# Attention layer: three small steps move from VectorE to GpSimd, the row maximum is chained, one more evacuation goes to VectorE

## The chip, the cores and the metric

The kernel runs on one core of one Trainium2 chip, in one launch. The metric is the device time of the program in microseconds (us); lower is better.

## What is computed

Two graph layers on x, 8 graphs of 2048 nodes with 128 features. Layer 0 is a masked softmax over four kinds of edges with a layer norm; the change does not touch it. Layer 1 is attention with four heads of 32 features under the 0/1 mask of the first graph's adjacency, then a residual and a layer norm:

```
def _L1_gnn_ref(x, adj, in_proj_w, in_proj_b, out_w, out_b):
    mask = jnp.where(adj[0] == 0, NEG, 0.0)
    q, k, v = heads(split(x @ in_proj_w.T + in_proj_b))
    scores = jnp.einsum('bhnd,bhmd->bhnm', q, k) / sqrt(D) + mask
    attn = jax.nn.softmax(scores, axis=-1)
    out = jnp.einsum('bhnm,bhmd->bhnd', attn, v)
    return out.reshape(B, N, E) @ out_w.T + out_b
x = _layernorm(x + _L1_gnn_ref(...), axis=-1)
```

## The kernel before, in words

Layer 0 fills about the first 1310 us. It leaves q and k (split into three parts for precision), v, the input of layer 1 and the mask as bf16 in DRAM. Layer 1 walks over 128 **tiles** of 128 rows, 16 for each graph. Tile i has four **heads** h. The keys of a whole graph (four heads of 2048 columns) and its v stay on chip and are loaded anew at each of the seven **graph boundaries**.

Every engine has its own program for a tile, written out by hand; semaphores tie them. In what follows "head step h of tile i" is TensorE's (PE's) part for one head:

- PE turns the probabilities of head h: four groups of four 128x128 transposes into two PSUM banks (`turn`, L1734, output `blocks`). Between them it makes the scores of the head two further on, in two halves of 1024 columns (`score`, L1718). It then adds a quarter of the previous tile's product with v (`values`, L1750, output `av`). In head step 0 it also transposes the inverted row sums of the tile before (`turn_wide`, L1759, input `inv_wide`), in head step 1 it projects tile i-2 (`project`, L1765). A `turn` of a group waits until the group two before it has been copied out of its bank.
- VectorE (DVE) adds the mask and takes the row maximum of each half (`masked`, L1858, one fused instruction and an accumulator read), joins the two maxima and negates them (`negate`, L1864). It copies the second of four groups of `blocks` to SBUF (`copy_blocks`, L1869). In head step 0 it divides (`divide`, L1878) and makes `inv_wide` (`invert`: L1882 reciprocal, L1886 widening to 128x128). In head steps 2 and 3 it adds the residual of tile i-2 (L1891, `z`), takes the moments (L1896, L1900), adds epsilon (L1904), and normalises (`finish_norm`, L1916).
- ScalarE (ACT) takes the exponential of the next head with its row sum (L1810) and copies the other three groups (L1815; `COPIES` says which group is whose).
- GpSimd (POOL) adds the output bias to the residual input (`residual`, L1692, reads `x1`) and takes the power -1/2 for the norm (`root`, L1696).
- SP issues every DMA, in one order. For each tile: it stores tile i-3 (L1638, waits for `normed_done`), loads q of tile i+1 head by head (L1603), then the tile's `x1` (L1634) and the mask of tile i+2 (L1616). In the last tile of a graph the next graph's keys stand between the loads of q, three DMAs for each head (L1610), all ahead of `x1`.

Two orders matter below. In POOL's loop `residual(i)` stands ahead of `root(i-2)`. On DVE `finish_norm(i-2)` is the last instruction of tile i; the copy of the next tile's first head stands behind it.

Of the kernel before, what the change touches and what calls it, by code (L numbers as in the profile page):

```python
# [32 lines left out]
P = 128  # L33
# [42 lines left out]
def constants(nc, hold, io):  # L76

    def sb(name, shape, dt=F32):
# [4 lines left out]
        half=sb("half", [P, 1]), masked0=sb("masked0", [P, 1]), high=sb("high", [P, 1]), ones=sb("ones", [P, 1]),  # L83
# [7 lines left out]
    with nc.Block() as block:  # L91
        @block.vector
        def _(dve):
            dve.reg_mov(c["spare", dve.engine], 0)

        @block.sync
        def _(sp):
            for dst, src in (("a", "a"), ("w_qkv", "w_qkv"), ("w_out", "w_out"), ("b_qk", "b_qk"),
                             ("b_v", "b_v"), ("b_out", "b_out")):
                sp.dma_start(c[dst][:], io[src]).then_inc(loaded, 16)  # L100
            sp.wait_ge(loaded, 6 * 16)
            sp.wait_ge(scaled, 1)
# [1420 lines left out]
def layer1(nc, dram, c, out):  # L1523

    with ExitStack() as hold:
# [17 lines left out]
        part_max = sb("part_max", [P, HEADS, 2])  # L1543
# [25 lines left out]
        scored, part_done, neg_max_done, prob_done = (sem(s) for s in ("scored", "part_done", "neg_max_done", "prob_done"))  # L1569
# [7 lines left out]
        COPIES = ("ADAA",) * HEADS  # L1577
# [16 lines left out]
        with nc.Block() as block:  # L1594
# [91 lines left out]
            @block.gpsimd  # L1686
            def _(pool):
                def residual(i, p, n):
# [5 lines left out]
                def root(i):  # L1694
# [3 lines left out]
                residual(0, 0, 1)  # L1698
                residual(1, 1, 1)
                with pool.Fori(1, TILES // 2) as g:  # L1700
                    for p in range(2):
                        residual(g * 2 + p, p, g + 1)
                        root(g * 2 + (p - 2))
                root(TILES - 2)
                root(TILES - 1)
# [99 lines left out]
            def _(act):  # L1805
                def probabilities(i, p, h):
                    act.wait_ge(neg_max_done, i * HEADS + (h + 1))
                    if h == 0 and not (static(i) and i < 2):
                        act.wait_ge(inv_done, i - 1)
                    nc.scalar.activation(t[:, h, :], t[:, h, :], ACT.Exp, bias=neg_max[:, h:h + 1],  # L1810
# [38 lines left out]
            def _(dve):  # L1849
                def masked(i, p, h, half, n):  # L1850
# [29 lines left out]
                def invert(i, p):  # L1880
                    dve.wait_ge(prob_done, i * HEADS + HEADS)
                    nc.vector.reciprocal(inv_sum[:], row_sum[p][:]).then_inc(inv_done, 1)  # L1882
                    dve.wait_ge(inv_done, i + 1)
                    if not (static(i) and i == 0):
                        dve.wait_ge(wide_turned, i)
                    nc.vector.tensor_copy(inv_wide[:], inv_sum[:].unsqueeze(2).broadcast_to([P, HEADS, HD])).then_inc(wide_done, 1)  # L1886

                def add_residual(i, p):
                    dve.wait_ge(projected, i + 1)
                    dve.wait_ge(res_done, i + 1)  # L1890
                    nc.vector.tensor_tensor(z[:], misc[:, P:2 * P], res[p][:], ALU.add).then_inc(z_done, 1)  # L1891
# [10 lines left out]
                def add_eps(i):  # L1902
                    dve.wait_ge(mv_done, i + 1)
                    nc.vector.tensor_scalar(var_eps[:], mean_var[:, 1:2], EPS, None, ALU.add).then_inc(eps_done, 1)  # L1904

                def norm(i, p):
                    add_residual(i, p)
                    moments(i)
                    gather_moments(i)
                    add_eps(i)  # L1910

                def finish_norm(i, p, n):
                    dve.wait_ge(rstd_done, i + 1)
                    if not (static(i) and i < 2):
                        dve.wait_ge(out_stored[p], 16 * (n - 1))
                    nc.vector.tensor_scalar(normed[p][:], z[:], mean_var[:, 0:1], rstd[:], ALU.subtract,  # L1916
                                            ALU.mult).then_inc(normed_done, 1)

                def step(i, p, g):
                    for h in range(HEADS):  # L1920
# [18 lines left out]
                        if behind and h == 3:  # L1939
                            add_eps(i - 2)  # L1940
                        for k in mine[1:]:
                            copy_blocks(i, p, h, k)
                        if more:
                            masked(*ahead[:3], 1, ahead[3])
                            negate(ahead[0], ahead[2])
                        if behind and h == 3:
                            finish_norm(i - 2, p, g)

                for h in range(2):
                    for half in range(2):  # L1950
                        masked(0, 0, h, half, 1)
                    negate(0, h)
# [7 lines left out]
                divide(TILES - 2)  # L1960
                invert(TILES - 1, 1)
                norm(TILES - 2, 0)
                finish_norm(TILES - 2, 0, TILES // 2)
                divide(TILES - 1)
                norm(TILES - 1, 1)
                finish_norm(TILES - 1, 1, TILES // 2)

# [48 lines left out]
```

## Time and profile before

| | |
|---|---|
| median of 3 runs | 3417.22 us (3415.06 to 3419.98) |
| profiled execution, its own time | 3419.12 us |
| its span, first to last instruction | 3417.2 us |
| busy share PE, weight loads, DVE, ACT, POOL | 95%, 81%, 80%, 79%, 21% |
| granted PE clock, mean | 0.975 |

The span is 1.9 us shorter than the execution's own time, which is 1.9 us above the median. Busy shares are means over both layers; for a single stage a stretch of the trace has to be read. A busy PE need not be at its peak, since the ends of matmuls are modelled.

### The profile page before, as it was taken

Reading aid. Unit: us, or ns where it says so; the run is one execution under the profiler, and the core shown is the slowest. Engines: PE = TensorE matmul, PEld = TensorE weight load, DVE = VectorE, ACT = ScalarE, POOL = GpSimd, SP = SyncE. Lnnn points to the kernel's source line nnn. Section 1 sums busy time; section 2 is a strip of 40 time slices with the busy share of each in tenths; the row PEclk is TensorE's granted clock in tenths of the full one; section 3 lists DMA queues with packets and bytes.
Section 4 is the critical chain, followed back from the end, with each engine's and each line's share of the span. In section 5 each row is a group of like instructions: output and inputs, shape, how many; then the busy total and the mean of one; then the engine's idle time right before and its main releaser. Section 6 shows DMA issues by size and latency. Waiting matters only on the chain.

```text
span 3417.2 us, 110043 instructions
## 1 busy us (share of the span) xinstructions
PE 3239.2 (95%) x35734; PEld 2766.7 (81%) x35734; DVE 2733.3 (80%) x6181; ACT 2708.7 (79%) x3852; POOL 708.6 (21%) x1547
## 2 busy tenths in 40 slices
PE   5769999999999996999999999999999999999999
PEld 4658999999999995887887887887887887887887
DVE  5546777777777774888888888888888888888887
ACT  4436777777777775998998998998998998998997
POOL 1324454555555551000000000000000000000000
PEclk8889999999999998999999999999999999999999
DMA  5558888889798864114114113114114113213211
GB/s 194 162 177 240 265 238 265 259 245 276 229 276 247 257 200 115 59 51 99 52 57 99 52 58 93 56 52 99 58 51 95 55 58 90 60 52 87 69 52 36
DMA packets 506580, 447.27 MB, mean 131 GB/s; under 512 B 52849, under 2 KB 462961, under 8 KB 490097
## 3 DMA queue, kind: packets, MB, share of 16 engines
q1 hardware_dynamic: 506480, 446.25, 45.0%
q14 instruction: 75, 0.61, 0.1%
q8 instruction: 25, 0.41, 0.0%
HBM read 325.72 MB, written 120.32 MB: 131 GB/s over the span
## 4 chain that ended last, share of the span: by engine, by line
PE 58%; issue 3%; DVE 0%; DMA 0%; ACT 0%; SPq 0%; POOL 0%; DVEq 0%; POOLq 0%
PE l_blocks_ L1734 27%; PE l_av_ L1750 15%; PE l_scores_ L1718 14%; PE l_misc_ L1765 2%; PE l_misc_ L1759 0%; DMA l_keys_<-kept_stacks 0%; ACT l_t_ L1810 0%; DVE l_pt_ L1869 0%; POOL l_rstd_ L1696 0%; SPq L1603 0%; DMA l_q_<-kept_stacks 0%; DVE l_t_ L1858 0%; ACT l_pt_ L1815 0%; DVE l_z_ L1891 0%; SPq L1610 0%
## 5 line engine op out<-in xcount | busy, mean ns | idle before, releaser
L1858 DVE CUSTOM_DVE_ANT_0 l_t_<-l_scores_,l_mask_ 128x1024 f32<-128x1024 f32 x1024 | 1221.7, 1213 | 40.5 <-DMA l_mask_<-kept_mask 18.4
L1734 PE MATMUL l_blocks_<-c_ident,l_t_ 128*128 128x128 f32 x8192 | 1177.7, 276 | 36.7 <-DVE l_pt_ L1869 33.1
L1734 PEld LDWEIGHTS l_blocks_<-c_ident,l_t_ 128*128 128x128 f32 x8192 | 923.4, 141 | 299.9 <-ACT l_pt_ L1815 177.5
L1810 ACT ACTIVATE l_t_<-l_t_,l_neg_max_ 128x2048 f32<-128x2048 f32 x512 | 1023.8, 2000 | 24.0 <-DVE l_neg_max_ L1864 24.0
L1815 ACT ACTIVATE l_pt_<-l_blocks_ 128x512 f32<-128x512 f32 x1536 | 855.4, 592 | 233.2 <-PE l_blocks_ L1734 233.0
L1718 PE MATMUL l_scores_<-l_keys_,l_q_ 96*128 96x512 f32 x2048 | 734.7, 440 | 22.7 <-DMA l_keys_<-kept_stacks 20.8
L1750 PE MATMUL l_av_<-l_pt_,l_v_ 128*32 128x128 f32 x16384 | 558.6, 278 | 0.0
L490 PE MATMUL l_av_<-l_xv_,l_pt_ 128*128 128x128 f32 x4096 | 524.8, 277 | 0.0
L1869 DVE COPY l_pt_<-l_blocks_ 128x512 f32<-128x512 f32 x512 | 354.1, 692 | 194.0 <-PE l_blocks_ L1734 192.9
L583 ACT ACTIVATE l_pt_<-l_blocks_ 128x512 f32<-128x512 f32 x512 | 291.9, 596 | 271.3 <-PE l_blocks_ L478 271.3
L490 PEld LDWEIGHTS l_av_<-l_xv_,l_pt_ 128*128 128x128 f32 x4096 | 493.4, 194 | 0.0
L1750 PEld LDWEIGHTS l_av_<-l_pt_,l_v_ 128*32 128x32 f32 x16384 | 420.1, 110 | 87.3 <-issue 86.4
L465 PE MATMUL l_scores_<-l_xt_,l_q_ 128*128 128x512 f32 x1536 | 437.8, 422 | 11.3 <-DMA l_q_<-kept_xt 8.5
L668 DVE CUSTOM_DVE_ANT_0 l_u_<-l_scores_,l_mask_ 128x1024 f32<-128x1024 f32 x256 | 313.4, 1224 | 143.7 <-PE l_scores_ L465 142.7
L1692 POOL TENSOR_TENSOR l_res_<-l_x_,c_b_out 128x128 f32<-128x128 f32 x128 | 58.6, 458 | 1446.5 <-DVE l_z_ L1891 974.1
L465 PEld LDWEIGHTS l_scores_<-l_xt_,l_q_ 128*128 128x128 f32 x1536 | 282.9, 198 | 61.6 <-DMA l_q_<-kept_xt 8.9
L1718 PEld LDWEIGHTS l_scores_<-l_keys_,l_q_ 96*128 96x128 f32 x2048 | 310.7, 192 | 26.2 <-issue 23.7
L688 DVE SCALAR_TENSOR_TENSOR l_t_<-l_u_ 128x2048 f32<-128x2048 f32 x128 | 293.4, 2292 | 21.4 <-PE l_blocks_ L478 9.2
L478 PE MATMUL l_blocks_<-c_ident,l_t_ 128*128 128x128 f32 x2048 | 292.1, 276 | 0.3
L478 PEld LDWEIGHTS l_blocks_<-c_ident,l_t_ 128*128 128x128 f32 x2048 | 249.0, 143 | 36.2 <-issue 3.0
L578 ACT ACTIVATE l_mask_<-l_adj_,c_masked 128x2048 bf16<-128x2048 int32 x128 | 256.0, 2000 | 10.3 <-DMA l_adj_<-adj 10.3
L590 ACT ACTIVATE l_t_<-l_t_,l_neg_max_ 128x2048 f32<-128x2048 f32 x128 | 256.8, 2006 | 6.3 <-DVE l_t_ L688 6.3
(79 smaller groups left out, 2272.3 us busy)
## 6 DMA issues: line engine op xcount, KB each, us to landing
l_adj_<-adj SPq DMA_DIRECT2D x128, 1024.0 KB, 5.8
l_mask_<-kept_mask SPq DMA_DIRECT2D x128, 512.0 KB, 3.4
kept_stacks<-l_qk_ SPq DMA_DIRECT2D x384, 128.0 KB, 3.1
kept_xt<-l_prep_ SPq DMA_DIRECT2D x127, 256.0 KB, 6.0
l_q_<-kept_stacks SPq DMA_DIRECT2D x1536, 16.0 KB, 1.6
l_keys_<-kept_stacks SPq DMA_DIRECT2D x96, 256.0 KB, 5.3
l_q_<-kept_xt SPq DMA_DIRECT2D x128, 128.0 KB, 2.2
kept_x1v<-l_x1v_ SPq DMA_DIRECT2D x128, 128.0 KB, 3.5
```

The costliest lines, as they stand in the source:

```text
L465: last = nc.tensor.matmul(scores[:, at:at + BANK], q[p][:, q_part, :], xt[buf][:, x_part, at:at + BANK], start=(s == 0), stop=(s == 2))
L478: last = nc.tensor.transpose(blocks[:, (g % 2) * BANK + k * P:(g % 2) * BANK + (k + 1) * P], t[p][:, m * P:(m + 1) * P], c["ident"][:])
L490: last = nc.tensor.matmul(av[:, 0:D], pt[:, m, :], xv[buf][:, m, :], start=(m == 0), stop=(m == NT - 1))
L668: nc.vector.tensor_tensor_reduce(out=u[:, cols], in0=scores[:, cols], in1=mask[p][:, cols], scale=1.0, scalar=-3.0e38, op0=ALU.add, op1=AL ...
L688: nc.vector.scalar_tensor_tensor(out=t[p][:], in0=u[:], scalar=LEAKY, in1=u[:], op0=ALU.mult, op1=ALU.max).then_inc(leaky_done, 1)
L1718: last = nc.tensor.matmul(scores[:, at:at + BANK], q[:, h, :], keys[:, h, at:at + BANK], start=True, stop=True)
L1734: last = nc.tensor.transpose(blocks[:, (g % 2) * BANK + k * P:(g % 2) * BANK + (k + 1) * P], t[:, h, m * P:(m + 1) * P], c["ident"][:])
L1750: last = nc.tensor.matmul(av[lanes, 0:P], v[:, m, lanes], pt[p][:, h, m, :], start=(m == 0), stop=(m == NT - 1))
L1810: nc.scalar.activation(t[:, h, :], t[:, h, :], ACT.Exp, bias=neg_max[:, h:h + 1], accum_out=row_sum[p][:, h:h + 1]).then_inc(prob_done, 1)
L1815: nc.scalar.activation(pt[p][:, h, g * BLOCKS:(g + 1) * BLOCKS, :].rearrange("p m n -> p (m n)"), blocks[:, (g % 2) * BANK:(g % 2 + 1) * B ...
L1858: nc.vector.tensor_tensor_reduce(out=t[:, h, cols], in0=scores[:, cols], in1=mask[p][:, cols], scale=1.0, scalar=-3.0e38, op0=ALU.add, op1 ...
L1869: nc.vector.tensor_copy(pt[p][:, h, g * BLOCKS:(g + 1) * BLOCKS, :].rearrange("p m n -> p (m n)"), blocks[:, (g % 2) * BANK:(g % 2 + 1) * ...
```

## The change

Five edits in layer 1. The reciprocal and its widening become GpSimd's `widen` (power -1 by a constant tile of -1, then a copy). Epsilon and the normalisation join the root on GpSimd as `norm`. GpSimd's order for a tile becomes `widen(i-1)`, `norm(i-2)`, `residual(i)`. The masked scores are kept negated: the second half's instruction starts from the minimum of the first, and its result is already the negated maximum, so `negate` goes and ACT scales by -1. The fourth group of head 2 is copied by DVE instead of ACT.

```diff
-        COPIES = ("ADAA",) * HEADS
+        COPIES = ("ADAA", "ADAA", "ADAD", "ADAA")
...
+                def widen(i, p):
+                    pool.wait_ge(prob_done, i * HEADS + HEADS)
+                    nc.gpsimd.tensor_tensor(inv_sum[:], row_sum[p][:], c["inverse"][:], ALU.pow).then_inc(inv_done, 1)
...
+                    nc.gpsimd.tensor_copy(inv_wide[:], inv_sum[:].unsqueeze(2).broadcast_to([P, HEADS, HD])).then_inc(wide_done, 1)
+                def norm(i, p, n):
+                    wait_apart(pool, c, mv_done, i + 1)
+                    nc.gpsimd.tensor_scalar(var_eps[:], mean_var[:, 1:2], EPS, None, ALU.add).then_inc(eps_done, 1)
                     pool.wait_ge(eps_done, i + 1)
                     nc.gpsimd.tensor_tensor(rstd[:], var_eps[:], c["half"][:], ALU.pow).then_inc(rstd_done, 1)
...
+                    nc.gpsimd.tensor_scalar(normed[p][:], z[:], mean_var[:, 0:1], rstd[:], ALU.subtract,
+                                            ALU.mult).then_inc(normed_done, 1)
...
+                    if not (static(i) and i == 0):
+                        widen(i - 1, 1 - p)
+                    if not (static(i) and i < 2):
+                        norm(i - 2, p, n - 1)
+                    residual(i, p, n)
...
-                    act.wait_ge(neg_max_done, i * HEADS + (h + 1))
+                    act.wait_ge(part_done, i * (2 * HEADS) + (2 * h + 2))
...
+                    if half == 1:
+                        dve.wait_ge(part_done, i * (2 * HEADS) + (2 * h + 1))
...
+                        out=t[:, h, cols], in0=scores[:, cols], in1=mask[p][:, cols], scale=-1.0,
+                        scalar=part_min[:, h:h + 1] if half else 3.0e38, op0=ALU.add, op1=ALU.min,
+                        accum_out=(neg_max if half else part_min)[:, h:h + 1]).then_inc(part_done, 1)
...
                     dve.wait_ge(res_done, i + 1)
+                    if not (static(i) and i == 0):
+                        dve.wait_ge(normed_done, i)
...
-                            if not (static(i) and i == 0):
-                                invert(i - 1, 1 - p)
```

GpSimd's loop over layer 1, before, one pass of two tiles (names in brackets are the semaphores waited for; an ISA row moves a register):

```order
L1691 ISA [waits l1_x1_loaded_0_]
L1692 TENSOR_TENSOR l_res_<-l_x_0_,c_b_out 128x128 [waits l1_z_done_]
L1696 TENSOR_TENSOR l_rstd_<-l_var_eps_,c_half 128x1 [waits l1_eps_done_]
L1692 TENSOR_TENSOR l_res_<-l_x_1_,c_b_out 128x128 [waits l1_z_done_,l1_x1_loaded_1_]
L1696 TENSOR_TENSOR l_rstd_<-l_var_eps_,c_half 128x1 [waits l1_eps_done_]
```

The same place in the changed kernel, from one `residual` to the next:

```order
L1702 TENSOR_TENSOR l_res_<-l_x_0_,c_b_out 128x128 [waits l1_z_done_,l1_x1_loaded_0_]
L1705 ISA
L1706 TENSOR_TENSOR l_inv_sum_<-l_row_sum_,c_inverse 128x4 [waits l1_prob_done_]
L1695 ISA
L1712 COPY l_inv_wide_<-l_inv_sum_ 128x128 [waits l1_wide_turned_,l1_inv_done_,made]
L1716 TENSOR_SCALAR l_var_eps_<-l_mean_var_ 128x1 [waits l1_mv_done_,made]
L1718 TENSOR_TENSOR l_rstd_<-l_var_eps_,c_half 128x1 [waits l1_eps_done_]
L1695 ISA
L1724 TENSOR_SCALAR l_normed_<-l_z_,l_mean_var_,l_rstd_ 128x128 [waits l1_out_stored_1_,l1_rstd_done_,made]
L1702 TENSOR_TENSOR l_res_<-l_x_1_,c_b_out 128x128 [waits l1_z_done_,l1_x1_loaded_1_]
```

The root and the normalisation of a tile now stand ahead of the residual two tiles on, and the widening of a tile stands directly behind the residual of that tile.

VectorE in head steps 2 and 3 of a tile, before (the second L1858 row of each pair is the accumulator read):

```order
L1869 COPY l_pt_<-l_blocks_ 128x512 [waits l1_turned_]
L1891 TENSOR_TENSOR l_z_<-l_misc_,l_res_ 128x128 [waits l1_res_done_,l1_projected_]
L1858 ISA l_t_,l_part_max_<-l_scores_,l_mask_ 128x1024 [waits made,l1_scored_,l1_turned_,l1_mask_loaded_0_]
L1858 ISA l_part_max_ 128x1
L1896 BN_STATS l_stats_<-l_z_ 128x6 [waits l1_z_done_]
L1858 ISA l_t_,l_part_max_<-l_scores_,l_mask_ 128x1024 [waits l1_scored_,made]
L1858 ISA l_part_max_ 128x1
L1864 TENSOR_SCALAR l_neg_max_<-l_part_max_ 128x1 [waits l1_part_done_]
L1869 COPY l_pt_<-l_blocks_ 128x512 [waits l1_turned_]
L1900 BN_AGGR l_mean_var_<-l_stats_ 128x2 [waits l1_stats_done_,made]
```

and in the changed kernel:

```order
L1903 COPY l_pt_<-l_blocks_ 128x512 [waits l1_turned_]
L1919 TENSOR_TENSOR l_z_<-l_misc_,l_res_ 128x128 [waits l1_normed_done_,l1_res_done_,l1_projected_]
L1896 ISA l_t_,l_part_min_<-l_scores_,l_mask_ 128x1024 [waits made,l1_scored_,l1_turned_,l1_mask_loaded_0_]
L1896 ISA l_part_min_ 128x1
L1924 BN_STATS l_stats_<-l_z_ 128x6 [waits l1_z_done_]
L1903 COPY l_pt_<-l_blocks_ 128x512 [waits l1_turned_]
L1896 ISA l_t_,l_neg_max_<-l_scores_,l_mask_,l_part_min_ 128x1024 [waits l1_part_done_,l1_scored_,made]
L1896 ISA l_neg_max_ 128x1
L1903 COPY l_pt_<-l_blocks_ 128x512 [waits l1_turned_]
L1928 BN_AGGR l_mean_var_<-l_stats_ 128x2 [waits l1_stats_done_,made]
```

A second copy has come in between the two halves, the negation behind them has gone, and the second half reads the first one's result.

## Rows read from the trace of the kernel before

**Rows 1.** Stretches: length, busy us (instructions) by engine, PE clock, DMA share, GB/s.

```profile
1591.25:1829.38 238.13, 238.13 (x3166) 194.07 (x3166) 211.46 (x481) 215.11 (x313) 15.11 (x30) 1.00 0.19 58
2499.84:2515.65 15.81, 15.81 (x213) 12.90 (x212) 14.11 (x33) 14.41 (x22) 1.01 (x2) 1.00 0.17 54
```

**Rows 2.** Waits in the whole span: us in total, times, longest us.

```profile
DVE l_normed_ L1916 <- POOL l_rstd_ L1696: 39.6, 10, 5.8
...
PE l_blocks_ L1734 <- DVE l_pt_ L1869: 33.1, 7, 5.2
```

**Rows 3.** Timeline at the second boundary: start us, us, instruction [idle before <-releaser].

```profile
1841.57 0.96 SPq L1634 DMA_DIRECT2D l_x_<-kept_x1v  x1
...
1844.67 0.71 PE L1718 MATMUL l_scores_<-l_keys_,l_q_ 96*128 96x512 f32 x2
...
1847.80 0.45 POOL L1692 TENSOR_TENSOR l_res_<-l_x_,c_b_out 128x128 f32<-128x128 f32 x1 [21.30 <-DMA l_x_<-kept_x1v]
1848.21 0.55 POOL L1696 TENSOR_TENSOR l_rstd_<-l_var_eps_,c_half 128x1 f32<-128x1 f32 x1
...
1850.04 1.11 PE L1734 MATMUL l_blocks_<-c_ident,l_t_ 128*128 128x128 f32 x4 [4.66 <-DVE l_pt_ L1869]
...
1850.94 0.42 PE L1759 MATMUL l_misc_<-c_ident,l_inv_wide_ 128*128 128x128 f32 x1
```

**Rows 4.** SP's waits ahead of that boundary, 1815 to 1842 us.

```profile
SPq L1638 <- DVE l_normed_ L1916: 7.7, 1, 7.7
```

**Rows 5.** SP's timeline at the same place.

```profile
1827.68 0.35 SPq L1638 DMA_DIRECT2D out<-l_normed_  x1
```

**Rows 6.** Timeline of a tile far from a boundary, head step 2 onward.

```profile
2507.49 0.60 PE L1734 MATMUL l_blocks_<-c_ident,l_t_ 128*128 128x128 f32 x4
...
2508.46 1.21 DVE L1858 CUSTOM_DVE_ANT_0 l_t_<-l_scores_,l_mask_ 128x1024 f32<-128x1024 f32 x1
...
2509.03 1.10 PE L1734 MATMUL l_blocks_<-c_ident,l_t_ 128*128 128x128 f32 x8
...
2510.17 0.69 DVE L1869 COPY l_pt_<-l_blocks_ 128x512 f32<-128x512 f32 x1 [0.25 <-PE l_blocks_ L1734]
...
2510.78 0.17 DVE L1900 BATCH_NORM_AGGREGATE l_mean_var_<-l_stats_ 128x2 f32<-128x6 f32 x1
...
2511.12 0.59 PEld L1734 LDWEIGHTS l_blocks_<-c_ident,l_t_ 128*128 128x128 f32 x4
...
2513.44 0.34 DVE L1916 TENSOR_SCALAR l_normed_<-l_z_,l_mean_var_,l_rstd_ 128x128 f32<-128x128 f32 x1
...
2514.67 0.71 PE L1718 MATMUL l_scores_<-l_keys_,l_q_ 96*128 96x512 f32 x2
...
2515.54 0.14 PEld L1759 LDWEIGHTS l_misc_<-c_ident,l_inv_wide_ 128*128 128x128 f32 x1
```

**Rows 7.** GpSimd's groups by form, whole span: busy us, mean ns | idle before.

```profile
L395 POOL TENSOR_SCALAR l_prep_f_<-l_xf_,c_a 128x128 f32<-128x128 f32 x128 | 78.2, 611 | 0.1
...
L394 POOL CAST l_prep_<-l_xf_ 128x128 fp32r<-128x128 f32 x128 | 37.1, 290 | 296.0 <-DVE l_xf_ L650 296.0
...
L410 POOL TENSOR_TENSOR l_square_<-l_neg_max_ 128x1 f32<-128x1 f32 x128 | 24.8, 193 | 0.0
```

**Rows 8.** One line of layer 0 by its source: ns min/median/max, first and last start.

```profile
L418 POOL CAST l_qk_<-l_qk_f_ x128: 396/777/863, 74.5 to 1302.8; 128x256 fp32r<-128x256 f32 x128
```

**Rows 9.** Instructions on the residual tile, same columns as rows 8.

```profile
L1692 POOL TENSOR_TENSOR l_res_<-l_x_,c_b_out x128: 452/458/462, 1342.9 to 3399.7; 128x128 f32<-128x128 f32 x128
```

**Rows 10.** Stretches of the tile behind a boundary, same columns as rows 1.

```profile
1850.94:1867.62 16.68, 16.68 (x212) 13.46 (x212) 14.11 (x33) 13.49 (x19) 1.01 (x2) 0.94 0.39 117
2632.66:2650.88 18.22, 18.22 (x212) 14.77 (x212) 14.21 (x33) 13.59 (x19) 1.00 (x2) 0.86 0.36 105
```

**Rows 11.** Timeline of the last tile.

```profile
3403.10 0.17 DVE L1900 BATCH_NORM_AGGREGATE l_mean_var_<-l_stats_ 128x2 f32<-128x6 f32 x1
...
3405.67 0.33 PE L1759 MATMUL l_misc_<-c_ident,l_inv_wide_ 128*128 128x128 f32 x1 [0.76 <-DVE l_inv_wide_ L1886]
```

More of the change, by code:

```diff
@@ L1687, in _, with ahead @@
             def _(pool):
+                spares = [pool.alloc_register(f"l1_spare{k}") for k in range(2)]
+                def ahead(*values):
+                    for spare, value in zip(spares, values):
+                        if not static(value):
+                            pool.reg_mov(spare, pool.to_reg(value))
+                    return [value if static(value) else spare for spare, value in zip(spares, values)]
                 def residual(i, p, n):
@@ L1692, in residual @@
                     nc.gpsimd.tensor_tensor(res[p][:], x1[p][:], c["b_out"][:], ALU.add).then_inc(res_done, 1)
-                def root(i):
+                def widen(i, p):
+                    pool.wait_ge(prob_done, i * HEADS + HEADS)
+                    nc.gpsimd.tensor_tensor(inv_sum[:], row_sum[p][:], c["inverse"][:], ALU.pow).then_inc(inv_done, 1)
+                    inverted, read = ahead(i + 1, i)
+                    pool.wait_ge(c["made"], 2)
+                    pool.wait_ge(inv_done, inverted)
+                    if not (static(i) and i == 0):
+                        pool.wait_ge(wide_turned, read)
+                    nc.gpsimd.tensor_copy(inv_wide[:], inv_sum[:].unsqueeze(2).broadcast_to([P, HEADS, HD])).then_inc(wide_done, 1)
@@ L1695, in root @@
+                def norm(i, p, n):
+                    wait_apart(pool, c, mv_done, i + 1)
+                    nc.gpsimd.tensor_scalar(var_eps[:], mean_var[:, 1:2], EPS, None, ALU.add).then_inc(eps_done, 1)
                     pool.wait_ge(eps_done, i + 1)
                     nc.gpsimd.tensor_tensor(rstd[:], var_eps[:], c["half"][:], ALU.pow).then_inc(rstd_done, 1)
-                residual(0, 0, 1)
-                residual(1, 1, 1)
-                with pool.Fori(1, TILES // 2) as g:
+                    rooted, stored = ahead(i + 1, 16 * (n - 1))
+                    pool.wait_ge(c["made"], 2)
+                    pool.wait_ge(rstd_done, rooted)
+                    if not (static(i) and i < 2):
+                        pool.wait_ge(out_stored[p], stored)
+                    nc.gpsimd.tensor_scalar(normed[p][:], z[:], mean_var[:, 0:1], rstd[:], ALU.subtract,
+                                            ALU.mult).then_inc(normed_done, 1)
@@ L1701, in _, with step @@
+                def step(i, p, n):
+                    if not (static(i) and i == 0):
+                        widen(i - 1, 1 - p)
+                    if not (static(i) and i < 2):
+                        norm(i - 2, p, n - 1)
+                    residual(i, p, n)
+                for i in range(4):
+                    step(i, i % 2, i // 2 + 1)
+                with pool.Fori(2, TILES // 2) as g:
                     for p in range(2):
-                        residual(g * 2 + p, p, g + 1)
@@ L1703, in _ @@
-                        root(g * 2 + (p - 2))
-                root(TILES - 2)
-                root(TILES - 1)
+                        step(g * 2 + p, p, g + 1)
+                widen(TILES - 1, 1)
+                norm(TILES - 2, 0, TILES // 2)
+                norm(TILES - 1, 1, TILES // 2)
             @block.tensor
@@ L1959, in _ @@
                 step(TILES - 1, 1, TILES // 2 - 1)
[L1960 to L1966, printed above, removed]
+                for i in (TILES - 2, TILES - 1):
+                    divide(i)
+                    add_residual(i, i % 2)
+                    moments(i)
+                    gather_moments(i)
 def program(nc, io, out):
```

43 lines of the change are left out of this document (6 added, 37 removed).

## Prediction, made blind

> **What bounds the kernel now.** I read the stretches first. Between two graph boundaries PE has work in all of its 238.13 us at the full clock, and in one tile in all of 15.81 us, while VectorE is busy for 14.11, ScalarE for 14.41 and GpSimd for 1.01 [rows 1]. So a tile costs what PE costs. Work taken from VectorE or ScalarE inside a tile buys nothing there, and the gaps that the trace gives to ScalarE's copies ahead of PE's weight loads are no lever either, since the matmuls run on through them.
>
> Next the list of waits, for what stops PE. One entry counts: 33.1 us in 7 waits on VectorE's copy, and seven is the number of graph boundaries. Beside it VectorE waits 39.6 us for GpSimd's root in 10 waits [rows 2]. The timeline of a boundary joins the two. SP issues `x1` of the graph's last tile at 1841.57, behind the keys. It arrives 6.2 us later; GpSimd starts the residual at 1847.80 and only then, at 1848.21, the root of a tile that has long had its moments. VectorE sits in `finish_norm` for that root with the next tile's first copy queued behind it, and PE waits 4.66 us for this copy. `turn_wide`, which follows, starts at 1850.94 [rows 3]. Left alone it would have come 0.98 us after the scores at 1844.67, as in a quiet tile (2514.67 to 2515.54 and 0.11 for the load) [rows 6]: at 1845.65. The boundary thus costs PE 5.3 us.
>
> Why is `x1` late? SP waited 7.7 us for a normalised tile before it could store it [rows 4]. The store goes out at 1827.68 [rows 5], and from there 24 DMAs of q and keys follow without a wait up to `x1`, 13.9 us later. Whatever makes that normalised tile earlier makes `x1` earlier.
>
> **The change, part by part.** *Inside a tile.* Gone from VectorE: four negations, reciprocal, widening, epsilon, normalisation; gone from ScalarE: one copy. All of it lies beside PE's 15.81 us: price 0. Added is VectorE's copy of head 2's last group, between the halves. It starts at 2508.46, where the second half stood, since its turn ends at 2507.49 + 0.60 [rows 6]. It takes 0.61 (0.69 less the 0.08 by which the next instruction overlaps a copy), the second half follows at 2509.07 and lets go after 1.14, at 2510.21. The copy of head 3 then starts 0.04 later than its 2510.17 and ends at 2510.90; PE loads for it at 2511.12. Cover left: some 0.15 us. The wait of the second half on the first delays nothing here, as the copy stands between, and in the other heads it costs about the 0.1 us that the negation gives back.
>
> *The widening on GpSimd.* It needs a power over 128x4 and a copy to 128x128. The trace has the power over 128x1, 0.55 [rows 3], and an ordinary narrow operation, 0.19 [rows 7]. If four columns cost one, 0.55; if the difference of 0.36 is paid for each, 0.19 + 4 x 0.36 = 1.63. Nothing tells which, so I take 1.0. The copy lies between the one-input cast, 0.29, and the two-input addition, 0.46 [rows 7, 9]; I take 0.30, the cast's form. For a hand-over I take 0.1, an estimate above the 0.04 between the turn that ends at 2510.13 and its copy [rows 6].
>
> *The norm on GpSimd.* Hand-over, epsilon 0.19, hand-over, power 0.55, hand-over, normalisation 0.61 as the nearest two-operand form [rows 7]: 1.65 us from the end of the moments at 2510.95, so 2512.60. On VectorE it ended at 2513.78 [rows 6]: 1.18 us earlier. With a second operation's price on the normalisation (0.30 more) it is 0.88.
>
> *Does GpSimd keep up in a quiet tile?* After the norm come the residual, 0.46, and at once the widening: 2510.99 (the 0.04 included) + 1.65 + 0.46 + 1.0 + 0.1 + 0.30 + 0.1 = 2514.60. PE wants it at 2515.54 [rows 6]: 0.94 to spare. Queued behind a late widening would be PE's `values` and all else of PE.
>
> *The boundary.* VectorE no longer stands behind the root. What is late next is `turn_wide`: it now waits for the widening, which stands behind the residual that waits for `x1`. From the start of the residual: 0.41 to the next operation [rows 3], then 1.0 + 0.1 + 0.30 + 0.1, in all 1.91 us (1.45 to 2.69) against 3.14 before (1847.80 to 1850.94). Saved 1.23 (0.45 to 1.69). To this comes `x1` itself: the store is 1.18 us earlier, and with it the 24 DMAs and the landing, if nothing else paces them (0 if the DMA engines do). Together 2.41 us a boundary (0.45 to 2.87); in all seven the distance from residual to `turn_wide` before was 2.86 to 3.15. Seven: 16.9 us (3.2 to 20.1). PE still waits about 2.9.
>
> *The clock.* The tile behind a boundary takes 16.68 to 18.22 instead of 15.81, at a granted clock of 0.94 to 0.86 [rows 10]; over seven boundaries this adds 11.4 us. PE had then idled over 4.5 us. Whether 2.9 us still brings the lower level the trace doesn't tell; I leave this at 0, with -11.4 (never) and +5.5 (always as in the longest) as bounds.
>
> *The end.* The last widening waits for the norm of tile 125 and a residual: 3403.27 + 1.65 + 0.46 + 1.0 + 0.5 = 3406.88 against 3405.67 [rows 11], +1.2, and about 0.3 for the last normalisation at 0.61 instead of 0.34: +1.5 (0.8 to 2.5).
>
> Sum: -16.9 + 1.5 = -15.4. From the profiled execution's 3419.1 that is 3403.7; this execution lies 1.9 above the median, so I put **3402** against 3417.2.
>
> **A rule against it.** The residual takes 452 to 462 ns in all 128 tiles of layer 1, where VectorE is 89% busy [rows 1, 9]. In layer 0 another operation, the cast of L418, takes 396 at best and 777 in the median [rows 8]. The Trainium skill, GPSIMD Engine Reference, Key points, says that GpSimd shares its SBUF interfaces with VectorE and contends with instructions that run in a two-port mode or have two SBUF inputs. By this rule the sum would stay as it is, since layer 1's long VectorE instructions read one operand from PSUM, and the residual agrees; if it held for other operand pairs too, the next rival would come true.
>
> **Rivals.**
> (a) *Slower: GpSimd is late for `turn_wide` in every tile.* It decides when the chain grows by more than 0.94. All upper ends together (+0.63, +0.16, +0.30) make it 0.15 late. If norm, residual and copy stretch as L418 does, by 0.96 of 1.37, that is 1.32: 0.38 late, in some 120 tiles 46 us, and 5 more at the boundaries: 3453. Against it speaks the steady residual.
> (b) *Slower: VectorE is late with the copy of head 3.* If the second half, which now reads its start from memory, takes over 0.15 longer, each further 0.1 costs 12 us: about 3414 to 3425. For it speaks the thin cover; against it that the fused instruction's time is its 1024 columns.
> (c) *No change.* The widening is at its upper ends and `x1` lands no earlier, because the keys' traffic sets its time: 7 x 0.45 - 2.5 = 0.7 gained, 3416 or 3417. At middle prices without the earlier `x1`: 7 x 1.23 - 1.5 = 7.1, 3410, at the border.
> (d) *More.* The shorter idling no longer brings the lower clock: 3402 - 11.4 = 3391.
>
> **How the numbers follow.** Forecast 0.53, (d) 0.20, (c) 0.15, (a) 0.09, (b) 0.03. 0.2%, or 6.8 us, is about what a measurement here can tell from no change: faster 0.73, same 0.15, slower 0.12. The range goes from 3388, the larger gain with most of the clock's, to 3414, well into (c); it leaves out (a) and (b) and part of (c).
>
> **What would show it.** A quiet tile stays at 15.81 with PE busy throughout. At the boundaries VectorE's wait for the root is gone, PE waits some 3 us for GpSimd's widening at `turn_wide`, and the store ahead goes out 1.2 us earlier in its tile. The power over 128x4 stands between 0.55 and 1.63. I am wrong if PE waits for GpSimd or VectorE in quiet tiles, or if `x1` lands as late as before.

## The result, and the profile after

The changed kernel takes 3445.49 us (median of 6 runs, 3440.96 to 3447.07) against 3417.62 for the kernel before, timed beside it: ratio 1.008, 95% interval 1.0067 to 1.0093. It is slower by 28 us; the forecast was 15 us faster, with a range that ended at 3414. The profiled execution took 3445.73 us, its span 3443.9.

The 26.7 us between the two spans come apart by the starts of `turn_wide`, one for each tile, in the two traces. Up to the first one: 3.4 us more (layer 0, which the change doesn't touch; among all profiled kernels here this start lies between 1341.2 and 1359.1). The 112 distances that touch no graph boundary: 1770.8 before, 1787.6 after, **+16.8**. The two tiles at each of the seven boundaries: 272.3 before, 274.8 after, **+2.5** where -16.9 had been forecast. From the second last `turn_wide` to the end of the span: 25.06 before, 29.11 after, **+4.1**.

Three stretches of the changed kernel, the tile ahead of the second boundary's `turn_wide`, the one behind it, and a tile far from a boundary (columns as in [rows 1]):

```profile
1837.65:1858.77 21.12, 16.41 (x213) 13.04 (x212) 15.40 (x29) 15.44 (x24) 3.34 (x6) 0.95 1.05 185
1858.77:1876.98 18.21, 18.16 (x211) 14.78 (x212) 11.96 (x22) 12.70 (x17) 3.31 (x6) 0.87 0.37 107
2498.31:2514.28 15.97, 15.92 (x213) 12.94 (x212) 13.57 (x26) 14.01 (x21) 3.31 (x6) 1.00 0.18 53
```

The quiet tile is 15.97 long where it was 15.81 [rows 1]. VectorE has 13.57 us of work in it, less than the 14.11 of before, and ScalarE 14.01 instead of 14.41: both are freer, and the tile is longer. The cause is one hand-over. Timeline of that kind of tile, head steps 2 and 3:

```profile
2522.69 0.08 DVE L1896 DVE_READ_ACCUMULATOR2_ANT l_part_min_<- 128x1 f32 x1
...
2522.90 0.67 DVE L1903 COPY l_pt_<-l_blocks_ 128x512 f32<-128x512 f32 x1
...
2523.49 1.28 DVE L1896 CUSTOM_DVE_ANT_0 l_t_<-l_scores_,l_mask_,l_part_min_ 128x1024 f32<-128x1024 f32 x1
2524.16 0.60 ACT L1851 ACTIVATE l_pt_<-l_blocks_ 128x512 f32<-128x512 f32 x1 [0.78 <-PE l_blocks_ L1770]
...
2524.69 0.08 DVE L1896 DVE_READ_ACCUMULATOR2_ANT l_neg_max_<- 128x1 f32 x1
2524.69 0.69 DVE L1903 COPY l_pt_<-l_blocks_ 128x512 f32<-128x512 f32 x1
2524.81 2.01 ACT L1846 ACTIVATE l_t_<-l_t_,l_neg_max_ 128x2048 f32<-128x2048 f32 x1
...
2526.81 1.06 ACT L1851 ACTIVATE l_pt_<-l_blocks_ 128x512 f32<-128x512 f32 x2
2527.44 0.91 PEld L1770 LDWEIGHTS l_blocks_<-c_ident,l_t_ 128*128 128x128 f32 x8 [0.31 <-ACT l_pt_ L1851]
```

The same place before:

```profile
2508.25 0.08 DVE L1858 DVE_READ_ACCUMULATOR2_ANT l_part_max_<- 128x1 f32 x1
...
2509.71 0.21 DVE L1864 TENSOR_SCALAR l_neg_max_<-l_part_max_ 128x1 f32<-128x1 f32 x1
2509.73 0.60 ACT L1815 ACTIVATE l_pt_<-l_blocks_ 128x512 f32<-128x512 f32 x1 [0.30 <-PE l_blocks_ L1734]
...
2510.22 2.00 ACT L1810 ACTIVATE l_t_<-l_t_,l_neg_max_ 128x2048 f32<-128x2048 f32 x1
...
2512.21 1.07 ACT L1815 ACTIVATE l_pt_<-l_blocks_ 128x512 f32<-128x512 f32 x2
...
2512.89 0.86 PEld L1734 LDWEIGHTS l_blocks_<-c_ident,l_t_ 128*128 128x128 f32 x8 [0.20 <-ACT l_pt_ L1815]
```

Before, the negated maximum was there at 2509.92, 0.30 us ahead of the exponential that reads it, which started 0.49 after the copy ahead of it on ScalarE. Now the maximum is read out at 2524.77, behind the fifth copy, and the exponential starts 0.65 after that copy: 0.16 late. ScalarE's next two copies are late by as much, and the weight load for PE's transposes stands idle for them for 0.31 us instead of 0.20. That is the 0.15 us of a tile, 112 times; the kernels below with the copy gone or elsewhere show it.

GpSimd's instructions by form (columns as in [rows 7]):

```profile
L1706 POOL TENSOR_TENSOR l_inv_sum_<-l_row_sum_,c_inverse 128x4 f32<-128x4 f32 x128 | 131.3, 1025 | 1.1 <-ACT l_t_ L1846 1.1
...
L1724 POOL TENSOR_SCALAR l_normed_<-l_z_,l_mean_var_,l_rstd_ 128x128 f32<-128x128 f32 x128 | 103.7, 810 | 22.0 <-POOL l_rstd_ L1718 21.6 <-issue 0.3
...
L1718 POOL TENSOR_TENSOR l_rstd_<-l_var_eps_,c_half 128x1 f32<-128x1 f32 x128 | 73.9, 577 | 10.6
...
L1702 POOL TENSOR_TENSOR l_res_<-l_x_,c_b_out 128x128 f32<-128x128 f32 x128 | 58.4, 456 | 92.8 <-DMA l_x_<-kept_x1v 92.8
...
L1712 POOL COPY l_inv_wide_<-l_inv_sum_ 128x128 f32<-128x128 f32 x128 | 37.0, 289 | 15.5
```

The power over 128x4 takes 1.03 us, the widening copy 0.29, the normalisation 0.81. And PE's waits (columns as in [rows 2]):

```profile
PE l_misc_ L1795 <- POOL l_inv_wide_ L1712: 33.7, 8, 4.8
```

Eight waits for GpSimd: the seven boundaries and the end, no quiet tile. Less the end's 2.27 they come to 31.4 us at the boundaries, where [rows 2] had 33.1 in 7 waits: the wait has changed its name and hardly its length. VectorE's 39.6 us for the root, the other entry there, are gone. Timeline of the second boundary (answers to [rows 3]; the store, further up, answers to [rows 5]):

```profile
1835.06 0.36 SPq L1639 DMA_DIRECT2D out<-l_normed_  x1
...
1849.80 1.05 SPq L1635 DMA_DIRECT2D l_x_<-kept_x1v  x1
...
1856.79 0.45 POOL L1702 TENSOR_TENSOR l_res_<-l_x_,c_b_out 128x128 f32<-128x128 f32 x1 [5.93 <-DMA l_x_<-kept_x1v]
1857.20 1.03 POOL L1706 TENSOR_TENSOR l_inv_sum_<-l_row_sum_,c_inverse 128x4 f32<-128x4 f32 x1
1858.35 0.29 POOL L1712 COPY l_inv_wide_<-l_inv_sum_ 128x128 f32<-128x128 f32 x1
...
1858.77 0.47 PE L1795 MATMUL l_misc_<-c_ident,l_inv_wide_ 128*128 128x128 f32 x1 [4.54 <-POOL l_inv_wide_ L1712]
```

Measured from the `turn_wide` of the tile (1837.65 here, 1829.38 before, the ends of the stretch in [rows 1]) the store goes out 2.59 us ahead instead of 1.70, 0.89 earlier. From there to the issue of `x1` it is now 14.7 us instead of 13.9, and `x1` takes 7.0 us to arrive instead of 6.2. The residual starts 19.1 us behind that `turn_wide`, not 18.4: the loads between have become slower. The last line of the view on the keys' tile tells how long their DMAs take, before and after:

```profile
DMA to landing us min/median/max: 3.2/5.3/7.7
```

```profile
DMA to landing us min/median/max: 3.5/6.1/8.1
```

Nothing in the diff concerns these loads. But the change adds a constant tile, `inverse`, and every tile allocated behind it lies 32 bytes further on in SBUF: by the programs' lists of allocations the keys begin at byte 22400 of a partition before (128 past a multiple of 256) and at 22432 after (160 past it).

### The profile page after: what moved, and what is told of

Its sections match the earlier page's. It is cut to its first block and busy times, and to the rows that moved or that the text cites. A ratio compares the mean times of both kernels' runs of the same rounds, so it can differ in the third digit from the quotient of the medians.

```text
span 3443.9 us, 110581 instructions
## 1 busy us (share of the span) xinstructions
PE 3258.1 (95%) x35734; PEld 2777.3 (81%) x35734; DVE 2666.1 (77%) x5285; ACT 2657.4 (77%) x3724; POOL 1003.7 (29%) x2060
## 5 line engine op out<-in xcount | busy, mean ns | idle before, releaser
L1846 ACT ACTIVATE l_t_<-l_t_,l_neg_max_ 128x2048 f32<-128x2048 f32 x512 | 1024.7, 2001 | 30.9 <-DVE l_neg_max_ L1896 24.9
L1851 ACT ACTIVATE l_pt_<-l_blocks_ 128x512 f32<-128x512 f32 x1408 | 792.0, 591 | 270.5 <-PE l_blocks_ L1770 270.3
L1896 DVE CUSTOM_DVE_ANT_0 l_t_<-l_scores_,l_mask_,l_part_min_ 128x1024 f32<-128x1024 f32 x512 | 656.4, 1282 | 67.4 <-DVE l_part_min_ L1896 66.9
L1903 DVE COPY l_pt_<-l_blocks_ 128x512 f32<-128x512 f32 x640 | 440.1, 688 | 288.3 <-PE l_blocks_ L1770 288.3
L1896 DVE CUSTOM_DVE_ANT_0 l_t_<-l_scores_,l_mask_ 128x1024 f32<-128x1024 f32 x512 | 619.7, 1210 | 25.9 <-DMA l_mask_<-kept_mask 18.6
L584 ACT ACTIVATE l_pt_<-l_blocks_ 128x512 f32<-128x512 f32 x512 | 291.8, 596 | 271.5 <-PE l_blocks_ L479 271.5
L1716 POOL TENSOR_SCALAR l_var_eps_<-l_mean_var_ 128x1 f32<-128x1 f32 x128 | 29.0, 226 | 1570.0 <-DVE l_mean_var_ L1928 1570.0
```

Source lines behind the costliest of these rows:

```text
L1851: nc.scalar.activation(pt[p][:, h, g * BLOCKS:(g + 1) * BLOCKS, :].rearrange("p m n -> p (m n)"), blocks[:, (g % 2) * BANK:(g % 2 + 1) * B ...
L1896: nc.vector.tensor_tensor_reduce(out=t[:, h, cols], in0=scores[:, cols], in1=mask[p][:, cols], scale=-1.0, scalar=part_min[:, h:h + 1] if ...
L1903: nc.vector.tensor_copy(pt[p][:, h, g * BLOCKS:(g + 1) * BLOCKS, :].rearrange("p m n -> p (m n)"), blocks[:, (g % 2) * BANK:(g % 2 + 1) * ...
```

## The experiments

Causes written down before the experiments: **P**, the place of the fifth copy between the halves costs the quiet tile its 0.15 us; **C**, the chained second half does it alone; **S**, the 32 bytes slow the keys and eat the gain at the boundaries; **N**, the keys' speed is the run's, or GpSimd's work disturbs them. Each kernel was timed beside the kernel before, and the ratio is to those runs. "Quiet tile" is the median of the 112 distances, "boundaries" the sum of the 14, "keys" the median of their DMAs to landing.

| kernel | us, median | ratio to before, 95% | quiet tile | boundaries | keys |
|---|---|---|---|---|---|
| before | 3411 to 3418 | 1 | 15.81 | 272.3 | 5.3 |
| the change | 3445.49 | 1.0067 to 1.0093 | 15.97 | 274.8 | 6.1 |
| four copies | 3424.79 | 1.0014 to 1.0033 | 15.81 | 270.6 | 6.0 |
| change, 256 bytes | 3429.02 | 1.0021 to 1.0046 | 15.95 | 260.7 | 5.2 |
| before, 32 bytes | 3433.94 | 1.0034 to 1.0061 | 15.80 | 286.1 | 6.0 |
| GpSimd only, 256 bytes | 3414.48 | 0.9979 to 0.9999 | 15.80 | 266.7 | 5.2 |
| copy in head 1, 256 bytes | 3413.78 | 0.9978 to 0.9996 | 15.80 | 263.7 | 5.3 |
| before, 64 bytes | 3430.83 | 1.0021 to 1.0045 | 15.80 | 284.3 | 6.0 |
| before, 128 bytes | 3409.56 | 0.9974 to 0.9992 | 15.80 | 264.2 | 4.9 |
| before, keys alone 32 bytes | 3428.97 | 1.0027 to 1.0054 | 15.78 | 283.3 | 6.0 |
| before, x1 first | 3382.28 | 0.9874 to 0.9905 | 15.81 | 235.6 | 5.1 |
| copy in head 1, 256 bytes, x1 first | 3381.05 | 0.9878 to 0.9908 | 15.80 | 229.8 | 5.2 |
| before, 128 bytes, x1 first | 3369.87 | 0.9864 to 0.9897 | 15.80 | 230.6 | 4.7 |
| copy in head 1, 128 bytes, x1 first | 3368.85 | 0.9859 to 0.9892 | 15.80 | 224.8 | 4.6 |

**Four copies.** The changed kernel without the fifth copy on VectorE.

```diff
-        COPIES = ("ADAA", "ADAA", "ADAD", "ADAA")
+        COPIES = ("ADAA",) * HEADS
```

> The changed kernel with COPIES back at four evacuations on VectorE. Theory P (the fifth copy, standing between the two halves on VectorE in head step 2, makes the negated maximum late for the exponential that ScalarE takes in head step 3): the quiet tile falls from 15.97 to 15.81 us and the whole by 17 us, to about 3428. Theory C (the chained second half, 1.28 us instead of 1.21 and with a wait of its own, is enough to make it late): the quiet tile stays above 15.9 and the whole above 3440. Both: the boundaries stay as they are, the keys still land in 6.1 us.

The quiet tile is back at 15.81, with the chain in place. A stretch of one:

```profile
2486.98:2502.77 15.79, 15.79 (x213) 12.86 (x212) 13.12 (x25) 14.37 (x22) 3.31 (x6) 1.00 0.18 54
```

PE is busy throughout, and ScalarE carries 14.37 us again without harm. P holds, C falls. What was not run is the fifth copy in head 2 with the negation kept, so its price without the chain is not known. The boundaries take 270.6 us, 4.2 less than in the changed kernel, though the keys are as slow; the second tiles behind them make up all of it (123.1 instead of 127.6); more on them below, under the clock.

**Change with 256 bytes.** The changed kernel with an unused tile behind `inverse`, so that every later one lies 256 bytes on and at its old place within 256.

```diff
-inverse=sb("inverse", [P, HEADS]),
+inverse=sb("inverse", [P, HEADS]), pad=sb("pad", [P, 56]),
```

> The changed kernel with 224 unused bytes behind the new constant, so that every later tile moves by 256 bytes from its old address instead of by 32. Theory S (the shift by 32 bytes slows the DMAs into the keys, and the slower keys eat what the boundaries were to gain): the keys land in 5.3 us instead of 6.1, x1 lands 1 to 1.6 us earlier, the boundaries shrink by 10 to 17 us in all, whole 3429 to 3436, quiet tile still 15.97. Theory N (the speed of the keys is that of the chip or of the run, or GpSimd's work disturbs it): no change, 3445.

The keys land in 5.2 us, the boundaries fall by 14.1 us to 260.7, the quiet tile stays at 15.95. S holds; N falls in so far as GpSimd's work is the same.

**Before with 32 bytes.** The old kernel with only the unused 16-byte tile reserved, which moves the later ones by 32.

```diff
-        half=sb("half", [P, 1]), masked0=sb("masked0", [P, 1]),
+        half=sb("half", [P, 1]), masked0=sb("masked0", [P, 1]), inverse=sb("inverse", [P, HEADS]),
```

> The kernel before with the new 16-byte constant tile reserved and nothing else, so that all later tiles move by 32 bytes. Theory S: the keys land in about 6.1 us instead of 5.3, each boundary stalls 1 to 2 us longer, whole 3424 to 3431. Theory N: 3417, keys as before.

Not one instruction differs, and the boundaries take 286.1 us instead of 272.3. S holds on the old kernel, N falls; the loss, 17 us by the medians, is somewhat above the 7 to 14 expected.

**GpSimd only.** The moved steps alone: 256 bytes reserved, four copies, the maximum joined and negated on VectorE as before.

```diff
-                        scalar=part_min[:, h:h + 1] if half else 3.0e38, op0=ALU.add, op1=ALU.min,
-                        accum_out=(neg_max if half else part_min)[:, h:h + 1]).then_inc(part_done, 1)
+                        op0=ALU.add, op1=ALU.max, accum_out=part_max[:, h, half:half + 1]).then_inc(part_done, 1)
...
+                            negate(ahead[0], ahead[2])
```

> Only the move of reciprocal, widening and normalisation to GpSimd: four copies on VectorE, the negation as before, addresses moved by 256 bytes. Theories P and S together: quiet tile 15.81, keys landing in 5.3 us, boundaries 2.4 us shorter each as predicted, end of the kernel 2 to 4 us longer: 3402 to 3406. If the slow keys belong to GpSimd's work (N): keys in 6.1 us, boundaries as before, 3418 to 3421.

The ratio is 0.9979 to 0.9999: 2.2 us gained by the medians, 3.8 by the ratio, and not the 11 to 15 expected. Of each boundary's two tiles the first gains (150.3 to 137.2 over seven), the second loses (122.0 to 129.5), and the end takes the 4.1 us more that it takes in the changed kernel.

**The fifth copy in head 1**, with 256 bytes and the chained maximum.

```diff
-        COPIES = ("ADAA", "ADAA", "ADAD", "ADAA")
+        COPIES = ("ADAA", "ADAD", "ADAA", "ADAA")
```

> The changed kernel with two edits: 256 bytes reserved in all where the new constant stands, and DVE's fifth copy taken in head 1 instead of head 2; the chained maximum stays. P (what costs a quiet tile 0.15 us is that the exponential of the head behind the fifth copy starts late, and only where it has no slack): a quiet tile at 15.81, and with the 256 bytes about 3412 (3407 to 3417). Rival (a fifth copy between the halves costs the same in any head): a quiet tile at 15.95 to 15.97, about 3429, as with the fifth copy in head 2.

The quiet tile is 15.80: five copies on VectorE cost nothing where the exponential behind them has slack. Here the maximum is read out at 2485.95, 0.47 us ahead of the exponential that waits for it (2486.42). That and the GpSimd-only kernel agree in time, so neither the chain nor the fifth copy buys anything.

**x1 first.** The kernel before, with one DMA moved.

```diff
+                    if load_after:
+                        load_x1(i, p)
                     for h in range(HEADS):
                         if not (static(i) and i == TILES - 1):
                             load_q(i + 1, h)
                         if load_after:
                             load_keys(b + 1, h)
-                    load_x1(i, p)
+                    if not load_after:
+                        load_x1(i, p)
```

> The kernel before with one edit: in the last tile of a graph SP issues x1 behind the store and ahead of the q and key loads instead of behind them. X (x1 behind the keys is the whole cause of a boundary's stall and so of the lower clock behind it): x1 lands some 13 us earlier, the seven boundaries of two tiles fall from 272.3 us to between 221 (14 quiet tiles) and 228, and the kernel to about 3370 (3366 to 3376). Rival K (the keys themselves are the next thing late, right behind x1): PE waits for a DMA of keys or q at the boundary, and more than half of the 51 us stays: above 3391.

36 us faster by the medians, 36.7 at the boundaries. X holds as the main cause: 36.7 of the 51 us above 14 quiet tiles were `x1` standing behind the keys. The other 14 are mostly K's kind, PE waiting for keys and q: six waits for q come to 7.8 us. Timeline of the second boundary, PE's waits:

```profile
1836.16 0.73 PE L1721 MATMUL l_scores_<-l_keys_,l_q_ 96*128 96x512 f32 x2 [0.40 <-DMA l_keys_<-kept_stacks]
...
1853.76 0.72 PE L1721 MATMUL l_scores_<-l_keys_,l_q_ 96*128 96x512 f32 x2 [1.30 <-DMA l_q_<-kept_stacks]
```

So 3370 was too low and K's 3391 too high: the next loads in the queue are late too, but by little.

**The same on the changed kernel**, with 256 bytes and the copy in head 1 (the three diffs above together).

> The changed kernel with 256 bytes reserved, the fifth copy in head 1, and x1 issued ahead of the keys in the last tile of a graph. X: boundaries as free as in the kernel before with the same order, quiet tiles at 15.81; what the move to GpSimd saved at the boundaries has nothing left to save, so it is no faster than that kernel, and slower by the longer end, some 2 to 4 us: about 3373 (3368 to 3379). Rival (the boundary holds another wait that GpSimd's order shortens): faster than the kernel before with the same order by over 3 us.

As far as these intervals tell, it is even with the old kernel with the same order; both had been expected some 10 us lower, for the loads just named. Behind the second boundary:

```profile
1837.59:1854.91 17.32, 16.07 (x214) 13.01 (x212) 13.82 (x26) 14.15 (x21) 3.31 (x6) 1.00 0.45 132
```

The clock is granted in full in this tile (1.00 in all seven, as in the kernel before with `x1` first), which is what mending S and P could not give back. PE's stops at these boundaries are 1.35 us at most. The 1.3 us missing from PE's busy time are the wait for q.

**Before with 64 bytes.** As with 32, and an unused tile of 32 more.

```diff
+        inverse=sb("inverse", [P, HEADS]), pad=sb("pad", [P, 8]),
```

> The kernel before with 64 bytes reserved at the place where the new constant stands, so that the keys' tile stays at a multiple of 64 bytes but not at the same place in 256 as before. S64 (what slowed the keys' DMAs is an address off a multiple of 64): keys land as before, 5.3 us in the median, time 3417 (3413 to 3421). Rival S256 (any move from the old place in 256 bytes does it): keys at 6.0, some 3430.

It is as slow as with 32. S64 falls: a multiple of 64 bytes is not enough.

**Before with 128 bytes.** The same with a larger tile; the keys begin at 22528.

```diff
+        inverse=sb("inverse", [P, HEADS]), pad=sb("pad", [P, 24]),
```

> The kernel before with 128 bytes reserved at the place of the new constant: q, keys and what follows lie at multiples of 256 bytes (the keys at 22528) where they lay 128 behind one; 32 and 64 bytes had both slowed it. A128 (any multiple of 128 bytes is as good): keys land in 5.2 to 5.3 us, time 3418 (3413 to 3422). Rival A256 (the smaller the remainder to 256 the better): keys land in under 5.0 and the boundaries shorten, under 3410. Rival O (only the old place is good): keys at 6.0, 3430.

Faster than the kernel before, 0.9974 to 0.9992: keys in 4.9 us, first tiles at the boundaries 143.6 instead of 150.3. The rival A256 has the sign right (the keys at a multiple of 256 are best), its 3410 is just met, and keys under 5.0 as it asked.

```profile
DMA to landing us min/median/max: 3.2/4.9/7.0
```

**The keys alone by 32 bytes**, everything behind them by 256, q by nothing.

```diff
+        ahead_of_keys = sb("ahead_of_keys", [P, 8])
         keys = sb("keys", [STACK, HEADS, N], F32R)
+        behind_keys = sb("behind_keys", [P, 56])
```

> The kernel before with the keys alone moved by 32 bytes: 32 bytes reserved ahead of their tile and 224 behind it, so that every later tile moves by 256 and q by nothing. SK (the address that the keys' 512-byte pieces are written to is what counts): keys land in 6.0 us, 3430 to 3434, as with every tile moved. Rival (q, v, mask, or the engines' operands at odd addresses are what slows the boundary): keys at 5.3, 3418.

```profile
DMA to landing us min/median/max: 3.3/6.0/8.3
```

The whole loss is there: it is the address of the keys' tile that counts.

**Both together**: x1 first and the keys at a multiple of 256, on the old kernel and on the changed one with the copy in head 1 (the diffs above, with `pad` of 24 columns in both).

> The kernel before with x1 issued ahead of the keys in the last tile of a graph, and 128 bytes reserved so that the keys lie at a multiple of 256. With x1 first, 14.3 us above 14 quiet tiles were left at the boundaries, where PE waits for keys and q by 0.4 and 1.3 us. R (this rest is the keys' traffic): faster keys take some 5 to 8 us of it, 3375 (3371 to 3378). Rival (the rest is the lower clock and the q loads, which the address does not touch): 3382, as without the 128 bytes.

> The changed kernel with the fifth copy in head 1, x1 ahead of the keys, and the keys at a multiple of 256. R: some 5 to 8 us under the version with the keys 128 behind one, 3375 (3371 to 3378). On the change itself: if moving steps to GpSimd is worth nothing once x1 comes early, it lies within 4 us of the kernel before with the same two edits; rival: it is over 4 us faster, since VectorE and ScalarE are freer.

They are the fastest of the study, 3369.87 and 3368.85. On the chip where they ran the kernel before took 3411.42, 4 to 7 us less than on the others, so of their distance to the kernels with x1 first alone (some 12 us in the medians) only what the ratios show counts, 0.0009 and 0.0018, or 3 and 6 us: the direction of R, that the rest is the keys' traffic, with intervals that overlap. The boundaries in the profiled executions fell by 5.0 us in both. Between the two the change is worth 1 us, less than these runs can tell.

## Why the prediction was wrong, by its steps

**What bounds the kernel**: right. PE sets the time of a quiet tile, and the boundary's stall is `x1` behind the keys; moving that one DMA removed 36.7 us.

**A quiet tile at price 0**: wrong, by 16.8 us. The step that failed is "Cover left: some 0.15 us", which looked at the copy of head 3 and PE's load behind it. The second half has a nearer reader, ScalarE's exponential of the next head, whose slack was 0.30 us (2509.92 to 2510.22). The working had the second half let go at 2510.21, and a row of ScalarE at 2510.22 would have shown that no cover was left. Counted from the read-out of the first half, the maximum was ready 1.67 us later before (2508.25 to 2509.92) and 2.08 after (2522.69 to 2524.77), 0.41 more, over a slack of 0.30: the copy adds 0.59 and the second half's length 0.07 (1282 ns on average, the first half 1210, L1896, 512 each), and the negation and its hand-over give back 0.25. Rival (b), VectorE late behind the fifth copy, named the right engine, gave it 0.03, and had the wrong reader. The chain's price of nothing was right: in the other three heads the second half waits 0.17 us for the first (66.9 us in 384 waits), and four copies leave the tile at 15.81.

**GpSimd's prices**: right in the main. Power 1.03 (1.0 forecast), copy 0.29 (0.30), normalisation 0.81 (0.61, upper end 0.91). The widening ends at 2529.31 and PE loads for it at 2530.14: 0.83 to spare where 0.94 was forecast. Rival (a) did not come about, and the residual at 456 ns kept its pace of [rows 9].

**The boundary**: the distance from the residual to `turn_wide`, 1.98 us (1.91 forecast), is right, and the wait moved to `turn_wide` as said. The store is 0.89 earlier, not 1.18: the normalisation's 0.2 and hand-overs. The step that failed is "with it the 24 DMAs and the landing, if nothing else paces them". They became slower, by an address that the text never looked at. With the address put back, the seven first tiles take 135.0 us where they took 150.3 (256 bytes) or 136.4 (copy in head 1): 15.3 and 13.9 saved of the 16.9. Rival (c), that x1 comes no earlier, is what happened, from a cause of its own.

The Trainium skill, "DMA: Bandwidth & Descriptors", section "How a descriptor splits into AXI transactions", says for reads that each transaction begins at a multiple of 256 bytes, and that a descriptor that begins elsewhere pays for the bytes from the boundary below. An estimate by that page for the keys' 512-byte pieces is 16, 20, 21 and 22 beats of 32 bytes at remainders of 0, 128, 160 and 192. The runs agree in order up to 160, with 4.9, 5.3 and 6.0 to 6.1 us; 192 gave 6.0, no more than 160, and the steps are not in the ratio of the beats. Here it is the written side, in SBUF, that was moved.

**The clock at 0**: wrong; "I leave this at 0" is a third step that failed. The second tiles take 5.6 us more after (127.6 against 122.0), 5.3 with address and fifth copy mended, about its bound of +5.5. Granted clock in slices of 1 us, before:

```profile
1850.00:1851.00 1.00, 0.96 (x5) 0.93 (x5) 0.82 (x4) 0.00 (x0) 0.00 (x0) 0.50 0.03 8
1851.00:1852.00 1.00, 1.00 (x18) 0.66 (x20) 1.00 (x3) 0.77 (x2) 0.00 (x0) 0.50 0.26 75
1852.00:1853.00 1.00, 1.00 (x24) 0.72 (x16) 1.00 (x2) 0.00 (x0) 0.00 (x0) 0.59 0.12 32
1853.00:1854.00 1.00, 1.00 (x13) 0.98 (x10) 0.26 (x3) 0.28 (x1) 0.00 (x0) 1.00 0.12 30
```

and after:

```profile
1858.00:1859.00 1.00, 0.23 (x1) 0.18 (x1) 0.00 (x0) 0.00 (x0) 0.52 (x2) 0.50 0.00 0
1859.00:1860.00 1.00, 1.00 (x17) 0.78 (x20) 0.00 (x0) 0.28 (x1) 0.00 (x0) 0.50 0.03 8
...
1862.00:1863.00 1.00, 1.00 (x6) 1.00 (x5) 0.00 (x0) 0.81 (x2) 0.00 (x0) 0.50 0.12 26
1863.00:1864.00 1.00, 1.00 (x7) 0.71 (x6) 0.73 (x2) 1.00 (x1) 0.00 (x0) 0.68 0.11 29
```

Before, PE worked under the lower of its two levels (0.50, 1.2 GHz) from 1850.0 to about 1852.8; after, from 1858.8 to about 1863.6. In both it fell while PE idled for the late tile. One boundary doesn't tell the whole: over all seven the mean granted clock of the second tile was 0.86 to 0.94 before and 0.86 or 0.87 after. The stop's length does not decide it. It is 4.5 to 5.2 us before and 4.2 to 4.8 after; four copies stop for 4.1 to 4.9, and their second tiles have 0.84 to 0.91. Shortening the stop did not bring the clock back either: with address and fifth copy mended the stops are 3.0 to 4.1 us and the clock 0.83 to 0.91, and even the shortest stop of the changed kernel with 256 bytes, 2.2 us, was followed by 0.90. Only with `x1` first, where the stops are 1.35 us at most, is it 1.00 in all seven. What is shown is that the second tiles carry more slow work; why the level comes back sooner at some boundaries than at others is not settled.

**The end at +1.5**: +4.1. The last `turn_wide` came 1.5 later, near the 1.2 forecast; the last normalisation with its hand-overs costs 0.8, where 0.3 was forecast. What was missed is the clock:

```profile
3429.84 0.33 PE L1795 MATMUL l_misc_<-c_ident,l_inv_wide_ 128*128 128x128 f32 x1 [2.27 <-POOL l_inv_wide_ L1712]
...
3430.10 5.37 PE L1786 MATMUL l_av_<-l_pt_,l_v_ 128*32 128x128 f32 x128
...
3435.92 0.29 DVE L1919 TENSOR_TENSOR l_z_<-l_misc_,l_res_ 128x128 f32<-128x128 f32 x1 [7.99 <-PE l_misc_ L1801]
...
3438.99 0.29 DVE L1919 TENSOR_TENSOR l_z_<-l_misc_,l_res_ 128x128 f32<-128x128 f32 x1 [1.92 <-POOL l_normed_ L1724]
...
3441.11 0.81 POOL L1724 TENSOR_SCALAR l_normed_<-l_z_,l_mean_var_,l_rstd_ 128x128 f32<-128x128 f32 x1 [0.17 <-issue]
```

PE waited 2.27 us for GpSimd and then needed 5.37 for the last products, which took 3.70 before: 1.7 us, at a granted clock that fell to the lower level. The stretch from the last `turn_wide` to the end of these products, after, before, and in the four-copies kernel (columns as in [rows 1]):

```profile
3429.84:3435.50 5.66, 5.66 (x130) 5.32 (x130) 0.00 (x0) 0.28 (x1) 0.00 (x0) 0.70 0.02 3
```

```profile
3405.67:3409.63 3.96, 3.96 (x130) 3.64 (x130) 0.00 (x0) 0.28 (x1) 0.00 (x0) 1.00 0.02 4
```

```profile
3409.93:3413.89 3.96, 3.96 (x130) 3.64 (x130) 0.00 (x0) 0.28 (x1) 0.00 (x0) 1.00 0.02 4
```

Four copies stop for the same 2.27 us and keep the full clock, so the stop by itself does not decide these 1.7 us; what does stays open. The new wait of `z` on the tile before's normalisation stands in the open for 1.92 us, but is no loss: the last two `z` are 3.07 us apart, and 3.01 before, when VectorE waited for the root and normalised itself.

**The sum.** Forecast -15.4, measured +27.9. With the address put back it is +12.4 (3429.02 against 3416.63), with the fifth copy in head 1 as well -4.3 (3413.78 against 3418.03). So 15.5 us were the address and 16.6 the fifth copy. What is then left lies 4.8 under the kernel before by the spans: -13.9 in the first tiles, +5.3 in the second, -1.0 in quiet ones, +4.0 at the end, +1.0 up to the first `turn_wide`, in rounded parts.

## What to carry to other kernels

When an instruction goes between two others on an engine that has room, look up every reader of what is queued behind it and that reader's own slack, not only the bottleneck's. A new small tile moves the addresses of all later ones: compare the allocations of the two programs, and try DMA destinations at multiples of 256 bytes. Before making a late load's chain shorter, ask whether the load itself can be issued earlier: one moved DMA gave 36 us, where the five edits gave 4 at best.

## What was not expected of the hardware

The median landing of the keys' DMAs was 4.9 us at a multiple of 256 bytes in SBUF, 5.3 at 128 past it, and 6.0 at 160 and at 192, with the old kernel's instructions unchanged. On GpSimd a power over 128x4 takes 1025 ns and over 128x1 577, so four columns cost neither one nor four times as much. VectorE's fused instruction takes 1282 ns when it starts from a value in SBUF and 1210 when it starts from a constant, and a dependent instruction behind it waits 0.17 us for its result.
